# Last graph convolution: bf16 one-hot turns and destination terms in three bf16 parts

**Trace summary.** The page is one execution under the profiler, slowest core; times in us unless marked ns, Lnnn a source line. Parts: engine busy times, 40 slices in busy tenths (PEclk is TensorE's granted clock), DMA queues, the critical chain, the costliest instruction groups (busy, mean ns, idle before and its releaser), DMA issues.

```text
span 2911.6 us, 33189 instructions
## 1 busy us (share of the span) xinstructions
PE 2106.6 (72%) x9183; PEld 1503.4 (52%) x9184; DVE 1762.5 (61%) x4186; ACT 444.8 (15%) x910; POOL 1378.8 (47%) x1321
## 2 busy tenths in 40 slices
PE   5203997567767767753498979889788888883897
PEld 3102776343333433632276757567566666662676
DVE  7729776346666664464556665662677777776343
ACT  1001221001111111030022121222111111110321
POOL 0850000677777750007777666610277777773000
PEclk9556998669898897786698989889888888886899
DMA  3221002344444433026555444410233333330100
GB/s 92 74 69 36 0 0 72 91 105 117 108 116 114 112 87 108 8 78 194 152 155 141 122 129 134 118 43 1 71 105 106 106 106 107 106 106 10 42 18 17
DMA packets 120188, 252.66 MB, mean 87 GB/s; under 512 B 34912, under 2 KB 64139, under 8 KB 119948
## 3 DMA queue, kind: packets, MB, share of 16 engines
q0 software_dynamic: 69216, 201.61, 25.4%
q1 hardware_dynamic: 50860, 49.74, 5.5%
HBM read 226.18 MB, written 24.82 MB: 86 GB/s over the span
## 4 chain that ended last, share of the span: by engine, by line
PE 39%; POOL 25%; DVE 18%; issue 12%; ACT 2%; DVEq 2%; DMA 2%; SPq 0%; ACTq 0%; POOLq 0%; PEldq 0%
POOL BIG L399 21%; PE PB L666 6%; PE PB L655 6%; PE PB L500 5%; DVE ACC L1275 4%; PE PB L488 4%; PE PB L438 3%; PE PB L529 3%; PE PB L566 2%; POOL BIG L377 2%; PE PB L422 2%; PE PB L526 1%; PE PB L626 1%; DVE BIG L1200 1%; PE PB L567 1%
## 5 line engine op out<-in xcount | busy, mean ns | idle before, releaser
L399 POOL DMA_INDIRECT BIG<-table,SRCI x832 | 829.4, 997 | 755.6 <-PEq L547 322.9
L399 POOL DMA_INDIRECT BIG<-parts,SRCI x416 | 428.1, 1029 | 416.6 <-DMA parts<-BIG 239.3
L1275 DVE TENSOR_TENSOR ACC<-ACC,PB 128x256 f32 x832 | 349.4, 420 | 449.0 <-PE PB L529 187.1
L526 PE MATMUL PB<-BIG,OH 128*128 128x256 f32 x832 | 262.4, 465 | 107.4 <-DMA BIG<-table,SRCI 74.5
L766 PE MATMUL PB<-BIG,WA 128*128 128x264 f32 x832 | 273.9, 472 | 68.4 <-DVE ACC L1699 36.9
L529 PE MATMUL PB<-BIG,OH 128*128 128x256 bf16 x1248 | 198.3, 311 | 129.0 <-DMA BIG<-parts,SRCI 97.1
L526 PEld LDWEIGHTS PB<-BIG,OH 128*128 128x128 f32 x832 | 180.5, 231 | 184.4 <-DMA BIG<-table,SRCI 84.4
L766 PEld LDWEIGHTS PB<-BIG,WA 128*128 128x128 f32 x832 | 174.8, 228 | 126.4 <-DVE ACC L1699 84.9
L529 PEld LDWEIGHTS PB<-BIG,OH 128*128 128x128 bf16 x1248 | 133.7, 110 | 194.2 <-DMA BIG<-parts,SRCI 95.9
L655 PE MATMUL PB<-XT,WA 128*128 128x320 f32 x640 | 193.6, 451 | 5.8 <-ACT HT L923 5.8
L666 PE MATMUL PB<-WB,HT 128*128 128x256 f32 x800 | 192.9, 384 | 6.6 <-DVE X L1529 6.0
(11 more groups left out here) (361 smaller groups left out, 2712.6 us busy)
## 6 DMA issues: line engine op xcount, KB each, us to landing
BIG<-table,SRCI POOLq DMA_INDIRECT x832, 2.8
table<-ACC SPq DMA_DIRECT2D x15, 660.0 KB, 3.4
BIG<-parts,SRCI POOLq DMA_INDIRECT x416, 3.1
swtab<-HT SPq DMA_DIRECT2D x25, 256.0 KB, 2.6
BIG<-swtab SPq DMA_DIRECT2D x5, 1280.0 KB, 13.0
parts<-BIG SPq DMA_DIRECT2D x5, 960.0 KB, 4.0
X<-in_x SPq DMA_DIRECT2D x1, 3072.0 KB
out<-X SPq DMA_DIRECT2D x4, 640.0 KB
```

The source lines that it names most:

```text
L399: g.indirect_dma_start(out=ring[:, k * width:(k + 1) * width], out_offset=None, in_=rows, in_offset=bass.IndirectOffsetOnAxis(ap=SRCI[:, n ...
L526: mm = pe.matmul(to, OH[:, h * P:(h + 1) * P], G[:, r * ROW:r * ROW + D], start=True, stop=True)
L1275: v.tensor_tensor(dst, dst, bank[:, k % 2 * D:(k % 2 + 1) * D], ALU.add).then_inc(sem(f"{st}_acc"), 1)
```

**Starting point.**

- time before, median of 3 runs: 2915.23 us (2912.16 to 2919.91)
- profiled execution, its own time: 2913.32 us
- span of the profile: 2911.6 us
- mean granted TensorE clock: 0.83
- last convolution, first gather to last sum: 2091.9 to 2640.2 us
- busy in 2100 to 2640 us: TensorE, VectorE, ScalarE, GpSimd: 451.38, 406.84, 74.26, 400.36 us

**Task.**

```python
def _L3_gnn_ref(x, edge_index, W, att_src, att_dst, bias):
    h = jnp.einsum('nf,fhd->nhd', x, W)            # 8 heads of 32 channels
    a_src = jnp.sum(h * att_src, axis=-1)
    a_dst = jnp.sum(h * att_dst, axis=-1)
    e = jax.nn.leaky_relu(a_src[src] + a_dst[dst], 0.2)
    e_max = jax.ops.segment_max(e, dst, num_segments=N)
    e_exp = jnp.exp(e - e_max[dst])
    denom = jax.ops.segment_sum(e_exp, dst, num_segments=N)
    alpha = e_exp / (denom[dst] + 1e-16)
    out = jax.ops.segment_sum(h[src] * alpha[:, :, None], dst, num_segments=N)
    return jax.nn.relu(out.reshape(N, -1) + bias)
```

**Patch.** A group's one-hot matrices are copied to bf16 by ScalarE (`narrow`) and turned in bf16; the turned ones stay bf16. The table of destination terms is split once, before the loop, into three bf16 parts, so that a slot's product has 48 columns; VectorE adds the three parts (`tensor_reduce`) ahead of the logits. ScalarE takes a group's exponentials before it copies turned matrices. TensorE waits for the split table before its first turn.

```diff
@@ -202,7 +202,9 @@
         COMBT = SMALL[0:8 * CH, 800:800 + P]
 
         AD = SMALL[:, 0:16 * NT]
-        OH4, OHT = WA, WB
+        OH4, OHT, OHS = WA, WB[:, 0:GRP * P].bitcast(BF16), WB[:, GRP * P:2 * GRP * P].bitcast(BF16)
+        IDENTB = WB[:, 2 * GRP * P:2 * GRP * P + P // 2].bitcast(BF16)
+        ADP = XS[:, 640:640 + 24 * NT].bitcast(BF16)
         WHEAD = XS[0:1, 0:512].bitcast(I32)
 
         WR, BR = CSTB[:, 12 * D + 16:12 * D + 32], CSTB[:, 12 * D + 32:12 * D + 40]
@@ -727,13 +729,13 @@
                 regs = [pe.alloc_register(f"{st}_win{k}") for k in range(GRP)]
 
                 def turned(g, r, first):
-                    pe.wait_ge(sem(f"{st}_oh"), g + 1)
+                    pe.wait_ge(sem(f"{st}_ohs"), g + 1)
                     for s in range(2):
                         if not first:
                             pe.wait_ge(sem(f"{st}_tpc"), 2 * g + s - 1)
                         for k in range(4):
-                            o = (r * GRP + s * 4 + k) * P
-                            mm = pe.transpose(PB[4 + s][:, k * P:(k + 1) * P], OH4[:, o:o + P], IDENT[:, :])
+                            o = (r % 2 * GRP + s * 4 + k) * P
+                            mm = pe.transpose(PB[4 + s][:, 0:2 * P].bitcast(BF16)[:, k * P:(k + 1) * P], OHS[:, o:o + P], IDENTB)
                         mm.then_inc(sem(f"{st}_turned"), 1)
 
                 def terms(g, r, n0):
@@ -742,13 +744,13 @@
                     pe.load(regs, WHEAD[0:1, ds(n0, GRP)])
                     for k in range(GRP):
                         w = pe.snap(regs[k], min_val=0, max_val=(NT - 1) * 8)
-                        mm = pe.matmul(PB[6 + r % 2][:, k * 16:k * 16 + 16].rearrange("p (a h) -> p a h", a=2), OHT[:, ((r % 2) * GRP + k) * P:((r % 2) * GRP + k + 1) * P],
-                                       AD.rearrange("p (a n) -> p a n", a=2)[:, :, ds(w, 8)], start=True, stop=True)
+                        mm = pe.matmul(PB[6 + r % 2][:, k * 48:k * 48 + 48].rearrange("p (q h) -> p q h", q=6), OHT[:, ((r % 2) * GRP + k) * P:((r % 2) * GRP + k + 1) * P],
+                                       ADP.rearrange("p (q n) -> p q n", q=6)[:, :, ds(w, 8)], start=True, stop=True)
                     mm.then_inc(sem(f"{st}_ad"), 1)
 
                 pe.sem_inc(sem(f"{st}_mm"), BODY)
+                pe.wait_ge(sem("g3_ad"), 1)
                 turned(0, 0, True)
-                pe.wait_ge(sem("g3_ad"), 1)
                 turned(1, 1, False)
                 terms(0, 0, 0)
 
@@ -932,23 +934,32 @@
             def copy_turned(g, r):
                 for s in range(2):
                     act.wait_ge(sem(f"{st}_turned"), 2 * g + s + 1)
-                    act.activation(OHT[:, (r * 2 + s) * 512:(r * 2 + s + 1) * 512], PB[4 + s][:, :], ACT.Copy).then_inc(sem(f"{st}_tpc"), 1)
+                    act.activation(OHT[:, (r * 2 + s) * 512:(r * 2 + s + 1) * 512], PB[4 + s][:, 0:2 * P].bitcast(BF16), ACT.Copy).then_inc(sem(f"{st}_tpc"), 1)
+
+            def narrow(g, r):
+                act.wait_ge(sem(f"{st}_oh"), g + 1)
+                act.activation(OHS[:, r % 2 * GRP * P:(r % 2 + 1) * GRP * P], OH4[:, r * GRP * P:(r + 1) * GRP * P], ACT.Copy).then_inc(sem(f"{st}_ohs"), 1)
 
             def exps(g, r):
                 act.wait_ge(sem(f"{st}_z"), g + 2)
                 act.activation(G[:, r * GRP * ROW:(r + 1) * GRP * ROW].rearrange("p (k c) -> p k c", c=ROW)[:, :, D:D + 8],
                                TMP[:, (r % 2) * 64:(r % 2 + 1) * 64].rearrange("p (k h) -> p k h", k=GRP), ACT.Exp).then_inc(sem(f"{st}_exp"), 1)
+            narrow(0, 0)
+            narrow(1, 1)
             copy_turned(0, 0)
             copy_turned(1, 1)
+            narrow(2, 2)
             exps(0, 0)
 
             def body(i, end):
                 for q in range(NG):
                     g = i * NG + q
+                    if q + 1 < end:
+                        exps(g + 1, (q + 1) % NG)
                     if q + 2 < end:
                         copy_turned(g + 2, q % 2)
-                    if q + 1 < end:
-                        exps(g + 1, (q + 1) % NG)
+                    if q + 3 < end:
+                        narrow(g + 3, (q + 3) % NG)
             turns(act, body)
 
             ln_root("f3")
@@ -1634,7 +1645,15 @@
             a_dst, bound, slope = AD[:, 0:8 * NT], AD[:, 8 * NT:16 * NT], SMALL[:, 850:850 + 8 * NT]
             line.step(v, v.tensor_tensor(h8(bound), h8(a_dst), UM.unsqueeze(1).to_broadcast([P, NT, 8]), ALU.add))
             line.step(v, v.tensor_scalar(slope, bound, 0.2, None, ALU.mult))
-            v.tensor_tensor(bound, bound, slope, ALU.max).then_inc(sem(f"{st}_ad"), 1)
+            line.mark(v.tensor_copy(IDENTB, IDENT[:, :]))
+            line.step(v, v.tensor_tensor(bound, bound, slope, ALU.max))
+            part = lambda n: ADP[:, 0:48 * NT].rearrange("p (a t n) -> p a t n", a=2, t=3)[:, :, n, :]
+            left = SMALL[:, 400:400 + 16 * NT].rearrange("p (a n) -> p a n", a=2)
+            ad2 = AD.rearrange("p (a n) -> p a n", a=2)
+            line.step(v, v.tensor_copy(part(0), ad2))
+            line.step(v, v.tensor_tensor(left, ad2, part(0), ALU.subtract))
+            line.step(v, v.tensor_copy(part(1), left))
+            v.tensor_tensor(part(2), left, part(1), ALU.subtract).then_inc(sem(f"{st}_ad"), 1)
             v.wait_ge(sem("table_stored"), (GNNS.index(st) + 1) * NC * 16)
             line.step(v, v.memset(ACC[:, :], 0.0))
 
@@ -1652,7 +1671,8 @@
                 v.wait_ge(sem(f"{st}_in{r}"), gathered)
                 v.wait_ge(sem(f"{st}_ad"), g + 1)
                 rows = G[:, r * GRP * ROW:(r + 1) * GRP * ROW].rearrange("p (k c) -> p k c", c=ROW)
-                terms = PB[6 + r % 2][:, 0:16 * GRP].rearrange("p (k c) -> p k c", c=16)
+                terms = TMP[:, 192:192 + 16 * GRP].rearrange("p (k c) -> p k c", c=16)
+                line.step(v, v.tensor_reduce(terms.rearrange("p k (a h) -> p k a h", a=2), PB[6 + r % 2][:, 0:48 * GRP].rearrange("p (k a t h) -> p k a h t", k=GRP, a=2, t=3), AX.X, ALU.add))
                 z, low = r8(TMP[:, (r % 2) * 64:(r % 2 + 1) * 64]), r8(TMP[:, 128:192])
                 line.step(v, v.tensor_tensor(z, rows[:, :, D:D + 8], terms[:, :, 0:8], ALU.add))
                 line.step(v, v.tensor_scalar(low, z, 0.2, None, ALU.mult))
@@ -1675,7 +1695,7 @@
             logits(0, 0, 16 * GRP)
             scale(0, 0, 0, GRP)
             regs = [v.alloc_register(f"{st}_row{k}") for k in range(GRP)]
-            per = 3
+            per = 4
 
             def body(i, end):
                 for q in range(NG):
```

**Effect.** Change in run time: +0.65%.

The changed kernel takes 2933.2 us (median of 9 runs, 2931.38 to 2938.36); the kernel before takes 2914.89 us (median of 10). The ratio is 1.0065, with a 95% interval of 1.0054 to 1.0075: slower by about 18 us. The profiled execution took 2931.55 us, its span 2929.5 us.

A forecast was written before the change was run, and what follows sets the result against it. It took GpSimd's back-to-back gathers in the last convolution as the bound. Tail plus 0.5 us and perhaps half a microsecond of contention, with preparation hidden, summed to plus 1 us: 2916 us, range 2909 to 2923.

The forecast's parts named there:

- GpSimd sets the pace: Last convolution: GpSimd issues 416 row gathers back to back over 533 us, about 10.2 us a group; other engines only follow.
- TensorE's saving: Last convolution: float32 turns (83 us) and terms (114 us) become single bf16 passes, without shortening the gathers.
- The reduction takes about 29 us and fits into VectorE's waits for rows: Last convolution: 384 elements a group, estimated 0.55 us each, 29 us in all, fitting VectorE's 87 us of waits.
- The tail gets half a microsecond longer: Behind the last gather, the reduction stands between landing and logits: plus 0.5 us.
- Half a microsecond of contention: While the three parts of the table are made: perhaps half a microsecond added to the path.
- None of this shortens the gathers: Last convolution: the change leaves the gathers no shorter, and the ring of four groups gives GpSimd some 16 us of slack.
- The way to a slower time that the prediction named: Last convolution: longer VectorE chain, TensorE at lower clock, group 10.2 to about 11 us, 26 us after slack, 2941 us; slower 0.14.

**Why the prediction was wrong.**

The main cause of the measured outcome: the added reduction made the one-hot that VectorE builds in each group start half a microsecond later behind the end of VectorE's wait for gathered rows (6.66 us in the median group instead of 6.19), and there it caught the issue of one gather in every group of the loop. Such a gather ends only 0.82 to 0.83 us after the one-hot's end: 49 of 49, with a median of 1.50 us instead of 0.95. The gathers' issues, which set the pace of the last convolution, sum to 425.7 us instead of 406.6, and these 19.1 us account for the 18.3 us by which the kernel got slower (2933.2 beside 2914.9).

This was shown from both sides. The changed kernel with the reduction ahead of VectorE's wait for rows took 2916.8 us; the changed kernel with the one-hot's row of numbers in PSUM, and all else as it was, took 2913.6 us; the kernel before with nothing but an unused reduction at that place took 2939.8 us. The kernel before, run beside these, took 2915.7 us.

Point by point:

- GpSimd sets the pace, and TensorE's saving is worth nothing: right. The turning of the one-hots and the products with the table of terms fell from 197.0 to 104.5 us of busy TensorE, and the kernel with all of this and the reduction moved took 2916.8 us beside 2915.7 for the kernel before.
- The reduction takes about 29 us and fits into VectorE's waits for rows: right as far as it goes. It took 29.0 us, and even 65 us of unused reductions, two a group in the kernel before, fitted (2919.9 us, with 20.2 us of waiting left).
- The tail gets half a microsecond longer: it got 0.2 us longer, 15.4 us instead of 15.2 from the last gather to the last sum. Half a microsecond of contention while VectorE prepares and splits the table: about right, the two gathers issued then took 1.13 and 1.11 us, 0.35 us more than two gathers of 0.95 us.
- "None of this shortens the gathers", and nothing was set for their getting longer in the loop: this is the step that failed. The sum took a gather's issue as fixed, the same whenever VectorE works, and this term, set at nothing, measured 19.1 us (with the 0.35 us just named). The trace of the kernel before already spoke against it. Durations ran from 942 to 1968 ns. About a quarter of the gathers, 100 of 416, took 1.00 to 1.15 us; all of these start while VectorE scales rows in SBUF, and end 0.82 to 0.83 us after the end of one such scaling. The longest, the 1968 ns, ran into the one-hots that VectorE builds ahead of the loop, and ended 0.82 us after the last of them. The prediction quoted the spread and did not ask what made it.

```profile
2098.90 3.50 DVE L1646 TENSOR_TENSOR WA<-IOTA,DREL 128x1024 f32<-128x1024 f32 x3
...
2101.25 1.97 POOL L399 DMA_INDIRECT BIG<-table,SRCI  x1 [0.30 <-issue]
```

- The way to a slower time that the prediction named, a longer chain on VectorE with TensorE at its lower clock, would have given 2941 us. It came near the size but is not what happened: with VectorE's chain longer by 1.3 us a group (the two unused reductions) the kernel took 2919.9 us. The mean granted clock in the last convolution did fall, from 0.82 to 0.77 of full speed, but it was 0.80 in the kernel with the one-hot's numbers in PSUM, which lost nothing, and 0.81 in the kernel before with one unused reduction, which lost 24 us.

Not tried: the order of exponentials and copies on ScalarE by itself. The two kernels that have the new order and few or no gathers held by the one-hot (2916.8 and 2913.6 us) were as fast as the kernel before, so it carries none of the loss.

**What to carry to other kernels.**

Where GpSimd issues gathers back to back and sets the pace, look at the spread of their durations, not at the median alone, and see in the timeline which VectorE operation the long ones start in. Work off the critical path can have a price by where it falls: here 0.59 us of it a group cost 18 us with the rest of the change and 24 us alone, 1.3 us cost 4 (0 to 6), and the same 0.59 us in an idle gap 1, which is not clear of noise. Moving one of the one-hot's two inputs to PSUM took the price away without moving any work.

**What the runs showed of the hardware.**

An indirect gather on GpSimd that starts while VectorE is in a tensor-tensor operation whose two inputs lie in SBUF is held. In the changed kernel, gathers that start 0.52 to 0.87 us into the 1.21 us one-hot end 0.82 to 0.83 us after the one-hot's end, in 49 cases of 49; in the kernel before, the 100 gathers of 1.00 to 1.15 us end as long after a scaling of rows, which also has two SBUF inputs. With one of the one-hot's inputs in PSUM, 47 gathers that started inside kept their 0.95 us. The adds of a PSUM tile to SBUF and the reductions from PSUM did not hold them either: in the kernel before, 66 gathers that started inside an add alone took 0.94 to 0.95 us, and in the kernel with two unused reductions, 51 gathers started inside a reduction, with a median of 0.95 us. A gather that starts 0.14 or 0.15 us ahead of the one-hot is not held (45 in the kernel before, 0.94 to 0.95 us), so the sensitive point lies at its beginning. One that starts 1.10 us into the one-hot shows nothing of a hold: its 0.95 us end 0.84 us after the one-hot as it is.

The Trainium skill, SBUF — State Buffer, section "Who interferes with whom", says that a VectorE instruction with two SBUF inputs contends with a GpSimd instruction that reads SBUF, and that the one that comes first keeps the shared port for its whole length. Where the one-hot comes first the trace agrees, with the 0.82 to 0.83 us from the one-hot's end. Where the gather comes first the measurement differs: the 45 one-hots that start 0.14 or 0.15 us behind a gather's start still take 1.21 us. A gather does hold VectorE's small tensor-scalar operation on SBUF (128x64), but not for the gather's whole length: in the kernel before, 50 of them that start 0.55 to 0.74 us behind a gather's start all end 0.01 to 0.02 us after the gather, and in the changed kernel ten that start in a gather's first 0.42 us take 0.19 to 0.22 us.

The same section of the Trainium skill tells of a probe in which a tensor-tensor operation did not stall a DMA, inferring that writing descriptors needs only the other half of the port. For these gathers, whose row numbers lie in SBUF, the measurement says otherwise: 1.51 us instead of 0.95. Whether it is the reading of the row numbers that is held, no run here shows.
